# Regrouping a fused attention and feed-forward kernel's TensorE products by data type

### What does this kernel compute?

```python
def xattn(ctx, x, mask):
    q = split_heads(layernorm(x) @ Wq + bq)
    k = split_heads(ctx @ Wk + bk)
    v = split_heads(ctx @ Wv + bv)
    logits = where(mask, q @ k.T / sqrt(16), -inf)
    return merge(softmax(logits) @ v) @ Wo + bo

def ffn(x):
    h = bitlinear(x, w_fc) + gate * (x @ v.T @ fast_b.T @ u.T)   # bitlinear: ternary weights x row scale
    r = max(h, 0)
    return bitlinear(r * r, w_proj)

x = x + tanh(g_xattn) * xattn(ctx, x, mask)
x = x + tanh(g_ffn) * ffn(layernorm(x))
```

### What was edited?

- Within each block, the steps are put in a new order: the mix of the sequence before, `S1` and the transposes make one fp32 stretch; then come fp32r products; then `Turn2`, `Shift` and `S2` as a second fp32 stretch; then fp32r products again. `Shift` now comes ahead of `S2`, and `Mix` at the start of the next block. The tail's list is rearranged too.
- The turned maxima go to columns 256 to 383 of `bank_mix` instead of 0 to 127. `Shift` no longer waits for the output sum, `Mix` waits for the output sum instead of the copied maxima, `Out` waits for the copied maxima, and `AttnHigh` waits for the turned maxima.
- Some down-projections use the other bank of `bank_f`, and waits follow the new order.

Blocks 1 and 2 in full, the start of block 3, and the other functions; blocks 0 and 3, the first group's insertions and the tail are regrouped in the same manner.

```diff
...
     block1 = [
-        (0, "S1", 1),
-        (-1, "Turn4", 3),
-        (0, "Max", 1, 0), (-1, "Norm4", 3),
-        (-2, "Down", 2), (0, "Max", 1, 1),
-        (-1, "Turn2", 3), (-1, "AttnHigh", 3), (-1, "AttnLow", 3),
-        (0, "XVal", 3), (1, "CtxHigh"), (0, "ValSum", 3), (-2, "Gain", 2), (-2, "Sum", 2), (1, "CtxLow"),
-        (0, "S2", 0), (0, "Exp", 0, 0), (0, "Exp", 0, 1),
-        (-1, "Out", 3), (-1, "OutSum", 3), (-1, "Stats2", 1), (-1, "Rstd2", 1),
+        (-1, "Mix", 3, 0), (-1, "Mix", 3, 1), (-1, "Evict", 3), (0, "ValSum", 3),
+        (0, "S1", 1), (-1, "Turn4", 3), (1, "XTurn", 1),
+        (0, "Max", 1, 0), (-1, "Norm4", 3), (1, "CtxHigh"), (1, "CtxLow"),
+        (-2, "Down", 2), (1, "XTHigh", 1), (1, "XTLow", 1), (0, "Max", 1, 1), (2, "XLoad"),
+        (-2, "Gain", 2), (-2, "Sum", 2),
         (1, "XProj", 0), (1, "Bias", 0),
-        (0, "Shift", 1), (0, "MaxRow", 1), (0, "ShiftLoad", 1), (0, "Load", 1),
-        (-2, "Down", 3), (-1, "Norm2", 1),
-        (0, "Mix", 0, 0), (0, "Mix", 0, 1), (0, "Evict", 0), (-2, "Gain", 3), (-2, "Sum", 3), (-2, "Store", 1),
-        (1, "XProj", 1), (1, "Bias", 1), (2, "CLoad"),
+        (-1, "Turn2", 3), (0, "Shift", 1), (0, "MaxRow", 1), (0, "ShiftLoad", 1),
+        (-1, "AttnHigh", 3), (-1, "AttnLow", 3),
+        (0, "S2", 0), (0, "Exp", 0, 0), (0, "Exp", 0, 1), (2, "CLoad"),
+        (1, "XProj", 1), (1, "Bias", 1),
+        (-1, "Out", 3), (-1, "OutSum", 3), (-1, "Stats2", 1), (-1, "Rstd2", 1), (0, "Load", 1),
+        (-2, "Down", 3), (-2, "Gain", 3), (-2, "Sum", 3), (-1, "Norm2", 1),
     ]
     block2 = [
-        (0, "ResBias", 1), (-1, "Keep", 0),
-        (0, "S1", 2),
-        (0, "Turn4", 0),
-        (0, "Max", 2, 0), (0, "Norm4", 0),
-        (-1, "Turn3", 1), (-1, "NtHigh", 1), (-1, "NtLow", 1),
+        (-1, "Keep", 0), (-2, "Store", 1),
+        (0, "Mix", 0, 0), (0, "Mix", 0, 1), (0, "Evict", 0), (0, "S1", 2), (0, "Turn4", 0), (0, "ResBias", 1),
+        (-1, "Turn3", 1), (-1, "NtHigh", 1),
+        (0, "Max", 2, 0), (-1, "NtLow", 1), (0, "Norm4", 0),
         (1, "XProj", 2), (1, "Bias", 2),
-        (0, "Turn2", 0), (0, "AttnHigh", 0), (0, "Max", 2, 1),
-        (-1, "LowRank"), (-1, "LowHigh"), (0, "AttnLow", 0), (-1, "LowLow"),
-        (0, "S2", 1), (0, "Exp", 1, 0), (0, "Exp", 1, 1), (1, "StackQ", 0),
-        (0, "Out", 0), (0, "OutSum", 0), (2, "XStats"),
-        (-1, "Up", 0),
-        (0, "Shift", 2), (0, "MaxRow", 2), (0, "ShiftLoad", 2), (-1, "Relu", 0), (-1, "Square", 0), (2, "XRstd"),
-        (1, "XProj", 3), (1, "Bias", 3), (1, "StackK", 0), (-1, "SqLow", 0),
-        (0, "Mix", 1, 0), (0, "Mix", 1, 1), (0, "Evict", 1),
+        (-1, "LowRank"), (-1, "LowHigh"), (0, "Max", 2, 1), (-1, "LowLow"),
+        (1, "XProj", 3), (1, "Bias", 3),
+        (0, "Turn2", 0), (0, "Shift", 2), (0, "MaxRow", 2), (0, "ShiftLoad", 2),
+        (0, "AttnHigh", 0), (0, "AttnLow", 0),
+        (0, "S2", 1), (0, "Exp", 1, 0), (0, "Exp", 1, 1), (1, "StackQ", 0), (1, "StackK", 0),
+        (-1, "Up", 0), (-1, "Relu", 0), (-1, "Square", 0),
+        (0, "Out", 0), (0, "OutSum", 0), (2, "XStats"), (2, "XRstd"), (-1, "SqLow", 0),
         (-1, "Up", 1), (-1, "Relu", 1), (-1, "Square", 1),
     ]
     block3 = [
...
-        (0, "Mix", 2, 0), (0, "Mix", 2, 1), (0, "Evict", 2), (-1, "Relu", 5), (-1, "Square", 5), (-1, "SqLow", 4),
...
+        (0, "Mix", 1, 0), (0, "Mix", 1, 1), (0, "Evict", 1), (0, "S1", 3), (0, "Turn4", 1),
+        (-1, "SqLow", 1), (0, "Max", 3, 0), (0, "Norm4", 1),
...
                 elif half == 0:
                     pe.wait_ge(vals_made, SG * (g - 1) + 3)
                 else:
-                    pe.wait_ge(xt_lo_made, 2 * g + 1)
+                    pe.wait_ge(vals_made, SG * g)
                 for c in range(DC):
                     for n in range(2):
                         mm = pe.transpose(x_bank(g, half)[:, (2 * c + n) * P:(2 * c + n + 1) * P],
...
                     pe.wait_ge(qk_biased, 2 * DC * (g + 1))
                     need(pe, w_split, 2)
                 elif b == 3 and not first_group(g) and not last_group(g):
-                    pe.wait_ge(xt_lo_made, 2 * (g + 1) + 2)
+                    pe.wait_ge(xt_lo_made, 2 * (g + 1) + 1)
                 else:
                     pe.wait_ge(vals_made, SG * g + b)
                 toks = slice(b * SEQ, (b + 1) * SEQ)
...
                 mm.then_inc(s1_done, 1)
 
             def shift(g, b):
+
                 pe.wait_ge(max_taken, 2 * (SG * g + b + 1))
-                need(pe, x1_made, SG * g + b - 1)
-                pe.transpose(bank_mix[:, 0:P], maxima[:, b, :], ident[:, :]).then_inc(max_turned, 1)
+                if b == 1 and first_group(g):
+                    pe.wait_ge(max_rows_made, 1)
+                pe.transpose(bank_mix[:, D:D + P], maxima[:, b, :], ident[:, :]).then_inc(max_turned, 1)
 
             def exp_scores(g, b):
                 n = SG * g + b
...
                 pe.wait_ge(exp_done, 2 * n + t + 1)
                 if t == 0:
                     pe.wait_ge(vals_made, n + 1)
-                    if b == SG - 1 and last_group(g):
-                        pe.wait_ge(x1_made, n)
-                    else:
-                        pe.wait_ge(max_rows_made, n + 2)
+                    need(pe, x1_made, n)
                 for quarter in (2 * t, 2 * t + 1):
                     for j in range(4):
                         h = 4 * quarter + j
...
 
             def out_proj(g, b):
                 pe.wait_ge(at_lo_made, SG * g + b + 1)
+                if b < 2 or not last_group(g):
+
+                    pe.wait_ge(max_rows_made, SG * g + b + 3)
                 split_product(bank_mix[:, D:2 * D], [(t[:, k, :], w[:, 3, k, :])
                                                      for w, t in ((w_hi, at_hi), (w_lo, at_hi), (w_hi, at_lo)) for k in range(DC)]
                               ).then_inc(o_projected, 1)
...
                 elif last_group(g):
                     pe.wait_ge(relu_made, HC * (g + 1))
                 else:
-                    need(pe, y_made, SG * (g - 1) + 3)
+                    need(pe, y_made, SG * g)
                 for c in range(DC):
                     for n in range(2):
                         mm = pe.transpose(bank_f[:, 0, (2 * c + n) * P:(2 * c + n + 1) * P],
...
                     pe.wait_ge(exp_done, 2 * SEQS)
                     if last_group(g) and b >= 2:
                         pe.wait_ge(y_made, SG * (g - 1) + b + 1)
+                elif b == 1 or bank == "f0":
+                    pe.wait_ge(nt_lo_made, 2 * (g + 1) + 1)
                 elif b == 0:
-                    pe.wait_ge(nt_lo_made, 2 * (g + 1) + 1)
-                elif b == 1:
                     pe.wait_ge(relu_made, HC * (g + 1))
                 else:
                     pe.wait_ge(y_made, SG * g + b - 1)
...
                 cols = slice(b * SEQ, (b + 1) * SEQ)
                 act.wait_ge(max_turned, SG * g + b + 1)
                 need(act, max_loaded[b % 2], 16 * max_loads * (PAIRS * (g - 1) + b // 2 + 1))
-                act.activation(max_rows[:, cols], bank_mix[0:HEADS, 0:P], ACT.Copy).then_inc(max_rows_made, 1)
+                act.activation(max_rows[:, cols], bank_mix[0:HEADS, D:D + P], ACT.Copy).then_inc(max_rows_made, 1)
 
             def exp_scores(g, b, t):
                 n = SG * g + b
...
 
             def attn_high(g, b):
                 act.wait_ge(attn_turned, SG * g + b + 1)
+                if b < 2 or not last_group(g):
+
+                    act.wait_ge(max_turned, SG * g + b + 3)
                 need(act, o_projected, SG * g + b)
                 act.activation(at_hi[:, :, :], bank_mix[:, 0:D].rearrange("p (c t) -> p c t", c=DC), ACT.Copy
                                ).then_inc(at_hi_made, 1)
```

More of the change, by code:

```diff
@@ L65, in period @@
     block0 = [
-        (-2, "Keep", 1),
-        (0, "S1", 0),
-        (-1, "Turn4", 2),
+        (-2, "Keep", 1), (-2, "SqLow", 5),
+        (-1, "Mix", 2, 0), (-1, "Mix", 2, 1), (-1, "Evict", 2), (0, "S1", 0), (-1, "Turn4", 2),
         (0, "Max", 0, 0), (-1, "Norm4", 2),
[L70 to L80, removed]
+        (-2, "Up", 6), (-2, "Relu", 6), (-2, "Square", 6),
@@ new lines, in period @@
+        (-2, "Up", 7), (-2, "Relu", 7), (-2, "Square", 7), (0, "Max", 0, 1),
+        (0, "XVal", 2), (0, "ValSum", 2), (-2, "SqLow", 6),
+        (-1, "Turn3", 0), (-1, "Turn2", 2), (0, "Shift", 0), (0, "MaxRow", 0), (0, "ShiftLoad", 0),
+        (-1, "AttnHigh", 2), (-1, "AttnLow", 2), (-1, "NtHigh", 0),
+        (1, "XTurn", 0), (-2, "SqLow", 7), (-1, "NtLow", 0),
+        (-1, "S2", 3), (-1, "Exp", 3, 0), (-1, "Exp", 3, 1), (1, "XTHigh", 0), (0, "ResBias", 0),
+        (-2, "Down", 0), (-2, "Gain", 0), (-2, "Sum", 0), (1, "XTLow", 0),
@@ L81, in period @@
+        (-1, "Out", 2), (-1, "OutSum", 2),
         (-2, "Down", 1), (-2, "Gain", 1), (-2, "Sum", 1),
-        (0, "StackQ", 1), (0, "StackK", 1), (-2, "Store", 0), (2, "XLoad"),
+        (0, "XVal", 3),
```

(66 more changed lines are left out.)

### What does the profiler show before the change?

One profiled execution on the slowest core, in us unless ns is written; L12 is line 12 of the kernel. 1 busy time (PEld: TensorE's weight loads), 2 busy tenths in 40 slices (PEclk: granted clock), 3 DMA queues, 4 the chain that ended last, 5 costly groups with the idle time before them and its releaser, 6 DMA issues.

```text
span 468.7 us, 13099 instructions
## 1 busy us (share of the span) xinstructions
PE 427.0 (91%) x4950; PEld 354.6 (76%) x4950; DVE 292.4 (62%) x620; ACT 252.2 (54%) x408; POOL 189.9 (41%) x208
## 2 busy tenths in 40 slices
PE   2588897879999999999999999999999999798986
PEld 2386686657888778987788788878897778677885
DVE  7554669626865677556964695568755564555544
ACT  3235532536854676457735675467645771477724
POOL 6113911513624353525425353334351443235544
PEclk9859777989999999999999999999999999999999
DMA  6681111141103410151115110331112101300010
GB/s 198 167 276 42 52 24 25 25 130 32 50 13 103 111 32 25 40 169 36 36 27 160 42 45 14 101 110 27 24 44 79 37 31 37 84 2 2 24 40 29
DMA packets 31386, 29.85 MB, mean 64 GB/s; under 512 B 6108, under 2 KB 28756, under 8 KB 31340
## 3 DMA queue, kind: packets, MB, share of 16 engines
q1 hardware_dynamic: 31084, 28.70, 21.9%
q10 hardware_dynamic: 256, 0.52, 0.4%
HBM read 16.34 MB, written 4.21 MB: 44 GB/s over the span
## 4 chain that ended last, share of the span: by engine, by line
PE 73%; issue 10%; DVE 6%; ACT 6%; POOL 2%; DMA 1%; ACTq 0%; SPq 0%; POOLq 0%; DVEq 0%
PE bank_f L783 12%; PE bank_x L654 8%; PE bank_mix L719 7%; PE bank_score L683 7%; PE bank_score L703 6%; PE bank_f L810 5%; PE bank_f L811 5%; PE bank_mix L591 5%; PE bank_x L591 3%; PE bank_mix L726 3%; PE bank_f L786 3%; ACT relu L931 2%; PE bank_f L591 2%; PE bank_mix L732 1%; DMA c_in<-in_ctx_t 1%
## 5 line engine op out<-in xcount | busy, mean ns | idle before, releaser
L1060 DVE TENSOR_REDUCE maxima<-bank_score 128x8 f32<-128x1024 f32 x64 | 78.0, 1220 | 50.6 <-PE bank_score L683 50.6
L1189 POOL TENSOR_TENSOR square<-relu 128x512 f32<-128x512 f32 (+1 forms) x72 | 74.9, 1043 | 83.5 <-ACT relu L931 80.8
L889 ACT ACTIVATE probs<-bank_score 128x1024 f32<-128x1024 f32 x64 | 62.0, 1020 | 17.9 <-PE bank_score L703 17.9
L931 ACT ACTIVATE relu<-bank_f,fc_scale 128x512 f32<-128x512 f32 (+1 forms) x72 | 45.5, 632 | 31.7 <-PE bank_f L786 31.7
L1117 DVE TENSOR_TENSOR sq_lo<-square,sq_hi 128x512 fp32r<-128x512 f32 (+1 forms) x72 | 46.0, 651 | 22.6 <-POOL square L1189 22.5
L1195 POOL TENSOR_TENSOR kept<-y,kept 128x256 f32<-128x256 f32 x32 | 23.7, 740 | 88.6 <-DVE y L1123 88.5
L810 PE MATMUL bank_f<-pj_tern,sq_hi 128*128 128x256 f32 x200 | 50.5, 291 | 0.0
L811 PE MATMUL bank_f<-pj_tern,sq_lo 128*128 128x256 f32 x200 | 48.5, 281 | 0.0
L683 PE MATMUL bank_score<-k_stack,q_stack 17*128 17x128 f32 x1024 | 40.1, 295 | 9.0 <-DMA q_stack<-qk 5.7
L683 PEld LDWEIGHTS bank_score<-k_stack,q_stack 17*128 17x128 f32 x1024 | 33.8, 196 | 17.0 <-issue 9.1
L783 PE MATMUL bank_f<-nt_hi,fc_tern 128*128 128x512 f32 (+1 forms) x144 | 46.4, 403 | 0.0
(11 more groups left out here) (160 smaller groups left out, 872.6 us busy)
## 6 DMA issues: line engine op xcount, KB each, us to landing
x_in<-in_x SPq DMA_DIRECT2D x8, 512.0 KB, 3.9
c_in<-in_ctx_t SPq DMA_DIRECT2D x8, 512.0 KB, 4.7
res<-in_x SPq DMA_DIRECT2D x16, 256.0 KB, 2.8
out_x<-kept SPq DMA_DIRECT2D x16, 256.0 KB, 2.3
q_stack<-qk SPq DMA_DIRECT2D x112, 32.0 KB, 2.0
k_stack<-qk SPq DMA_DIRECT2D x112, 32.0 KB
q_stack<-max_rows SPq DMA_DIRECT2D x128, 2.0 KB
fc_in<-in_w_fc_t SPq DMA_DIRECT2D x1, 1024.0 KB, 5.4
```

Source lines behind the costliest of these rows:

```text
L889: act.activation(probs[:, 8 * t:8 * (t + 1), :].rearrange("p h t -> p (h t)"), bank_score[:, 2 * t:2 * t + 2, :].rearrange("p r n -> p (r ...
L931: act.activation(relu[:, u % 2, cols], bank_f[:, u % 2, 0:cols.stop - cols.start], ACT.Relu, scale=fc_scale[:, u:u + 1]).then_inc(relu_mad ...
L1060: dve.tensor_reduce(maxima[:, b, 0:HEADS].rearrange("p (j r) -> p r j", r=QUARTERS)[:, 2 * t:2 * t + 2, :], bank_score[:, 2 * t:2 * t + 2, ...
L1189: pool.tensor_tensor(square[:, u % 2, cols], relu[:, u % 2, cols], relu[:, u % 2, cols], ALU.mult).then_inc(square_made, 1)
```

### How long did it take before?

| what | value |
|---|---|
| time, median of 3 | 469.06 us |
| profiled execution: time, span | 470.53 us, 468.7 us |
| PE busy over the span | 427.0 us (91%) |
| DVE, ACT, POOL busy over the span | 62%, 54%, 41% |
| window 226 to 279 us: PE, DVE, ACT, POOL busy of 53.0 us | 52.61, 36.55, 32.18, 22.00 us |
| first 120 us: PE busy | 92.3 us |
| last 49 us (420 to 469): PE busy | 41.15 us |
| granted TensorE clock from 120 us on | 1.00 |
| ACT eviction of the mix (L897), mean | 598 ns |
| DVE reduction for the maxima (L1060), mean | 1220 ns |

### What was expected?

TensorE was taken to set the time in the steady groups: 469 us, less 8 for borders, less 3 for removed waits, plus 2 for new tight spots, gave 460 us, range 452 to 468, with a 0.78 chance of over 0.5% faster.

### Did it help?

New time over old: 1.0322, so slower.

The changed kernel took 485.23 us (median of 4 runs, 481.64 to 490.07) against 469.68 us (468.54 to 470.87) for the kernel before: ratio 1.0322, 95% interval 1.0268 to 1.0377. The profiled execution took 482.51 us with a span of 480.7 us, 12.0 us above the span before.

A forecast was written before the change was run, and what follows sets the result against it.

The forecast's parts named there:

- borders between fp32 and fp32r products: On TensorE, entering and leaving an isolated fp32 stretch costs about 0.2 us; removing borders saves 0.25 us x 32 blocks, 8 us.
- the waits for the output sum (4.5 us) and for the copied maxima (3.4 us): TensorE waits before the transpose of the turned maxima and before the mix; both were to go, 7.9 us together.
- the 3 us counted: Part of the 7.9 us of removed TensorE waits taken as saved, as other waits would take their place.
- the 2 us charged for all new tight spots: Cost allowed for new waits, such as the mix's turn with 1.1 us for a 0.6 us eviction on a busy ScalarE.
- a way to slower: Block 2's eviction queues on ScalarE, the turn waits over 0.6 us; similar 0.5 us waits in every block: 474 us.

### Why was the prediction wrong?

Forecast were 460 us; measured were 485.2 us. The cause of the loss is not the order on TensorE but what the same list does to the engines that serve it: steps that nothing needs yet stand ahead of steps that TensorE is about to wait for. With VectorE's order in one block repaired alone the kernel took 473.9 us; with two steps of the tail moved as well 467.3 us, level with the kernel before (ratio 0.9971, interval 0.9930 to 1.0013); with one VectorE stall in the first group removed too 462.2 us (four runs), against 468.8 us for the kernel before measured beside it.

- **That borders between fp32 and fp32r products cost time, 0.2 us for an isolated fp32 stretch and 1 us per group, was right.** Without the waits that the timeline names, a middle group took 50.2 us before, 49.2 us in the changed kernel and 49.1 us with the repairs. With two mixes per group put back between fp32r products, everything else as repaired, they cost 0.18 us each; that the rest of the 1.0 to 1.1 us is borders too was not tried by itself.
- **That the move of the turned maxima to the other half of their PSUM bank removes the waits for the output sum (4.5 us) and for the copied maxima (3.4 us) was right as to these waits;** both are gone. But the transposed maxima then waited 5.5 us for the reductions and the mix 0.6 us, so 1.8 us of these 7.9 us remained, against the 3 us counted.
- **The step that failed is the 2 us charged for all new tight spots.** The sum was 469 us, less 8 for borders, less 3 for waits removed, plus these 2. The prediction looked for them at one place, the eviction of the mix behind the scores; in the middle groups TensorE never waited for that. It did not follow VectorE's and GpSimd's lists. In block 3 the low part of a squared tile stood ahead of the maxima: VectorE began the reductions 3 us after the scores were ready, and TensorE waited 1.5 us per group, more than the 1.0 us that the borders gave. Moving that low part behind the maxima took 11.3 us off the median, and 8.4 us off the five middle groups in the profiled run.
- **The tail and the first group were not worked out at all.** The tail grew by 7.3 us: the rounding of a turned context stood behind two exponentials, a relu and a square on ScalarE (a 3.42 us wait), and a normalisation behind three low parts and a gain on VectorE (3.45 us). Moving these gave 6.5 us of the tail back. In the first group a VectorE product that had taken 0.29 us took 4.60 us beside a GpSimd product, and TensorE waited 4.48 us behind it; placed behind the maxima that TensorE waits for, it no longer made TensorE wait.
- **A price that the sum lacked is the clock behind a wait.** Behind each of the two tail waits the granted clock fell to 0.50, the lower of its two levels (1.2 GHz), which cost 3.3 us in all; with these waits cut to 1.59 and 0.88 us it stayed at 1.00 there. In the middle groups the pair of waits of block 3, 0.8 and 0.7 us with 0.4 us of transposes between, was followed by such a fall in some groups and not in others: in the run with only the tail repaired the second scores took 1.93 us behind it instead of 1.17, and the middle groups 52.0 us each instead of 51.0. In the kernels without that pair the granted clock was 1.00 from 120 to 410 us. The Trainium skill, page "TensorE: Matmul & The Clock Gate", section "What's actually happening", says that the clock is set by how busy the engine has recently been; the traces agree in so far as the clock was at 0.50 behind the two long waits in the tail and at 1.00 where they had been shortened.
- The prediction had named a way to slower: waits of 0.5 us in every block, from a queue ahead of the mix's eviction in block 2, for 474 us. The direction came out that way but neither the place nor the size did: waits came in one block of four, in the tail and at the start, and the time was 485.2 us.

Still open is the spread between runs. The changed kernel's runs spread by 8.4 us, those with both repairs by 12.5 us, and those of the kernel before by 5.5 us. In the traces the first scores of the third group start anywhere from 122.5 to 134.7 us across the five repaired kernels, with different granted clocks in the first 100 us (0.50 to 0.74 from 20 to 40 us); what decides this from run to run was not tried.

### What carries over to other kernels?

When all engines walk one list, read a new order once for each engine: for every step that the busiest engine is about to wait for, name what stands ahead of it on the engine that makes it, and what that in turn waits for. Grouping products by type on TensorE is worth having (0.2 us per isolated stretch here), but moving a border's step by one place moves the work of three other engines, and one misplaced product of 0.7 us on VectorE cost more per middle group than the borders gave. Work out the first rounds and the tail by themselves, and price a wait on TensorE above its length, since the clock may fall behind it.

### What did the runs show of the hardware?

- A VectorE product of 128x256 fp32 from SBUF to SBUF with a scalar took 4.60 us instead of 0.29 us (4.60 to 4.62 us in all five traces with that order), and ended 0.16 us after a GpSimd product of 5.39 us that had begun 0.95 us before it; placed later, it took 1.72 us and ended 0.15 us after GpSimd's. Reductions out of PSUM ran beside the same GpSimd product unslowed, at 1.22 us. The Trainium skill, page "SBUF — State Buffer", section "Who interferes with whom", says that VectorE and GpSimd share a port pair which one instruction holds until it ends, and that such scalar products can use it while reductions do not; the trace agrees with both.
- Two short waits of TensorE (0.82 and 0.70 us), 0.4 us of work apart, were followed by a fall of the granted clock to 0.50 in some groups, and by none in others. In one such group, in the run with only the tail repaired, the fall stretched 4.6 us of work to 7.7 us.
- Inside an fp32 stretch no border showed between products of different tile shapes: mix (128x32), scores (17x128) and turn (128x128) followed each other at 1.01 and 1.11 us; standing apart in the kernel before, the mix took 1.01 us too.
